# Two feed-forward tiles normalised, rounded and partly turned inside the last batch of the attention ahead of them

**Trace summary.** How to read it: one execution, slowest core, us unless ns; L and a number is a source line. 1 busy time by engine, 2 the same in 40 slices (tenths; PEclk the granted TensorE clock), 3 DMA queues, 4 the chain that set the end, 5 groups by cost and what they waited for, 6 DMA issues and landing times. The chain is left out here.

```text
span 1065.6 us, 20165 instructions
## 1 busy us (share of the span) xinstructions
PE 982.8 (92%) x7516; PEld 774.5 (73%) x7516; DVE 757.1 (71%) x1646; ACT 646.3 (61%) x1700; POOL 325.4 (31%) x381
## 2 busy tenths in 40 slices
PE   5889999998479999888999999999999999999587
PEld 4678888876335555456888888888888888888475
DVE  5768988787369888167677677676777777676366
ACT  4678888777257877455455555455455455555175
POOL 5766677456343340520020020201002020000572
PEclk9899999999889999989999999999999999999899
DMA  7120121000091000530000000000000000000013
GB/s 276 66 109 2 46 86 41 2 2 2 16 302 59 1 2 1 179 99 1 1 21 1 1 21 1 21 1 2 20 2 21 1 1 1 2 1 2 0 41 119
DMA packets 20128, 41.80 MB, mean 39 GB/s; under 512 B 1216, under 2 KB 4544, under 8 KB 19520
## 3 DMA queue, kind: packets, MB, share of 16 engines
q1 hardware_dynamic: 20032, 40.53, 11.5%
HBM read 36.33 MB, written 4.19 MB: 38 GB/s over the span
## 5 line engine op out<-in xcount | busy, mean ns | idle before, releaser
L1479 ACT ACTIVATE c_h<-c_bank_b 128x512 fp32r<-128x512 f32 x64 | 38.2, 597 | 158.5 <-PE c_bank_b L1397 158.5
L650 POOL TENSOR_TENSOR a_probs<-a_probs,a_inv 128x256 f32<-128x256 f32 (+1 forms) x128 | 110.3, 888 | 69.8 <-DVE a_inv L747 69.5
L1493 ACT ACTIVATE probs<-c_score,c_neg_max 128x256 f32<-128x256 f32 x256 | 119.2, 480 | 9.8 <-DVE c_neg_max L1564 9.7
L513 ACT ACTIVATE a_probs<-a_s,a_neg_max 128x128 f32<-128x128 f32 (+1 forms) x256 | 104.2, 435 | 27.6 <-DVE a_neg_max L735 27.2
L1554 DVE TENSOR_TENSOR c_l<-c_bank_b,c_h 128x512 fp32r<-128x512 f32 x64 | 44.3, 691 | 104.6 <-ACT c_h L1479 104.6
L44 PE MATMUL c_acc<-VO_h,c_l 128*128 128x512 f32 x256 | 101.2, 396 | 1.9 <-DVE c_l L1554 1.9
L1484 ACT ACTIVATE c_pT_h<-c_turn 128x512 fp32r<-128x512 f32 x128 | 69.6, 596 | 50.2 <-PE c_turn L1387 50.2
L45 PE MATMUL c_acc<-VO_l,c_h 128*128 128x512 f32 x256 | 100.0, 391 | 0.0
L46 PE MATMUL c_acc<-VO_h,c_h 128*128 128x512 f32 x256 | 99.9, 390 | 0.0
L1237 POOL TENSOR_TENSOR c_ctx_raw<-c_ctx_raw,c_table 128x1024 f32<-128x1024 f32 x8 | 19.0, 2381 | 229.1 <-PE c_bank_b L1397 212.3
L1564 DVE TENSOR_REDUCE c_neg_max<-c_score 128x2 f32<-128x512 f32 x128 | 81.7, 680 | 0.8
(11 more groups left out here) (246 smaller groups left out, 2928.3 us busy)
## 6 DMA issues: line engine op xcount, KB each, us to landing
w_raw<-in_w SPq DMA_DIRECT2D x8, 1024.0 KB, 5.5
wq<-in_wq SPq DMA_DIRECT2D x1, 4096.0 KB, 22.8
c_ctx_raw<-in_ctx SPq DMA_DIRECT2D x8, 512.0 KB, 3.5
wo<-in_wo SPq DMA_DIRECT2D x1, 4096.0 KB, 13.9
out<-g_x SPq DMA_DIRECT2D x16, 256.0 KB, 2.0
g_x<-in_x SPq DMA_DIRECT2D x7, 512.0 KB, 6.9
wq_raw<-in_wq SPq DMA_DIRECT2D x4, 256.0 KB, 5.0
a_ctx_raw<-in_ctxT SPq DMA_DIRECT2D x8, 128.0 KB, 3.0
```

The source lines that it names most:

```text
L513: last = act.activation(probs[i % 2][:, 2 * pair + j, at], s[:, 2 * pair + j, at], ACT.Exp, bias=neg_max[:, pair, q, j:j + 1], accum_out=s ...
L650: last = pool.tensor_tensor(p, p, inv[:, pair, q, :].unsqueeze(2).broadcast_to([P, 2, (q + 1) * P]), ALU.mult)
L1493: last = act.activation(probs[p % 2][:, i, :], score[h][:, t, :], ACT.Exp, bias=neg_max[:, i:i + 1], accum_out=sums[:, i:i + 1])
```

**Old kernel.**

- median of 3 runs: 1076.05 us (1071.77 to 1076.82)
- profiled execution, time: 1067.52 us
- its span, first to last instruction: 1065.6 us
- PE busy: 982.8 us (92%)
- DVE busy: 757.1 us (71%)
- ACT busy: 646.3 us (61%)
- POOL busy: 325.4 us (31%)
- mean granted clock of TensorE: 0.976

**Computes.**

```python
x = x + _L0_xattn_ref(_layernorm(x), ctx_512, Wq, Wkv_expand, Wout)
x = x + _L0_ffn_ref(_layernorm(x), W1, W2)
...
def _act_quant(x):
    scale = 127.0 / clip(max(abs(x), axis=-1), 1e-05)
    return clip(round(x * scale), -128, 127) / scale
h = silu(_act_quant(x) @ _weight_quant(W1).T)      # 512 -> 2048
return _act_quant(h) @ _weight_quant(W2).T         # 2048 -> 512
```

**Change tried.**

`END0` gets one more piece, `xt0`, between `pv3'` and `out0'`. In the last batch POOL normalises tiles 0 and 1 into `y` (`early_tokens`) ahead of `normalise(7, 3)`; DVE rounds tile 0 (`quantise_early_tokens(0)`) ahead of `split_c(7, 2)` and tile 1 behind `split_c(7, 3)`; PE turns tile 0 in `xt0`, and ACT copies it to `early_xqT` behind its last `split_c`. The results lie in store units that the attention no longer uses.

The statistics of the last batch (`new_stats(7)` on DVE) and POOL's `feed_forward_deviations(7)` leave the attention. DVE now takes them first thing in the feed-forward block (`measure_last_tiles`), and POOL makes their `rstd` in front of tile 8. The feed-forward loop begins at t = -2: `up` of tile 0 reads `early_xqT` without a wait, tile 1's transposes read `early_xq[1]`, and POOL and DVE begin with tile 2; the counts of the semaphores are shifted accordingly.

```diff
           ["S3", "lnt0+", "lnt1+", "v1", "pv1", "proj3", "T2"]]
-END0 = ["pv2'", "T3'", "pv3'", "out0'", "out1'"]
+END0 = ["pv2'", "T3'", "pv3'", "xt0", "out0'", "out1'"]
 MEANS0 = {(2, 1): ["S1", "pv3'", "proj1", "out0'", "mean0", "T0"], (5, 2): ["S2", "v0", "out1'", "pv0", "mean1", "proj2", "T1"]}
...
                 own = b + (1 if kind in ("proj", "v") or "~" in x else 0) + (2 if "+" in x else 0) - (1 if "'" in x else 0)
+                if kind == "xt":
+                    own = 0
                 if not 0 <= own < B:
...
-def layer0_attention(nc, io, X, mv, rstd, ident, identb, store, w1, w2, w_mean):
+def layer0_attention(nc, io, X, mv, rstd, ident, identb, store, w1, w2, w_mean, early):
     SCALE = float(HD0) ** -0.5
...
         y = store.place("y0", 26, [P, TPB, D])
+        early_xq, early_xqT, early_s1 = early
+        early_yr = store.place("early_yr", 27, [P, D])
+        early_amax, early_unit, early_scale = (m.sb(n, [P, TPB]) for n in ("early_amax", "early_unit", "early_scale"))
+        early_y_ready, early_quant, early_turned = m.sem("early_y_ready"), m.sem("early_quant"), m.sem("early_turned")
         yT_h = m.sb("yT_h0", [P, DC, S], F32R)[:], store.place("a_yT_h1", 19, [P, DC, S], F32R)
...
+                def turn_early_tokens(out):
+                    pe.wait_ge(early_quant, 1)
+                    for c in range(DC):
+                        last = pe.transpose(out[:, 0:D // 2].bitcast(BF16)[:, c * P:(c + 1) * P], early_xq[0][:, c * P:(c + 1) * P],
+                                            identb[:, :])
+                    last.then_inc(early_turned, 1)
...
                         add_sums(i, out)
+                    elif kind == "xt":
+                        turn_early_tokens(out)
                     else:
...
                 split_c(B - 1, 3)
+                act.wait_ge(early_turned, 1)
+                act.activation(early_xqT.rearrange("p c t -> p (c t)"),
+                               work[bank_of["xt", 0, 0]][:, 0:D // 2].bitcast(BF16), ACT.Copy)
...
+                def early_tokens():
+                    pool.wait_ge(y_turned, TILES)
+                    for i in range(TPB):
+                        pool.tensor_scalar(y[:, i, :], X[:, i, :], mv[:, i, 0:1], rstd[:, i:i + 1], ALU.subtract, ALU.mult
+                                           ).then_inc(early_y_ready, 1)
...
                         normalise_y(b + 3, 1)
+                    if b == B - 1:
+                        early_tokens()
                     normalise(b, 3)
...
                         feed_forward_deviations(b - 1)
-                feed_forward_deviations(B - 1)
...
                         measure(7)
+                def quantise_early_tokens(i):
+                    one = slice(i, i + 1)
+                    dve.wait_ge(early_y_ready, i + 1)
+                    dve.tensor_reduce(early_amax[:, one], y[:, i, :], AX.X, ALU.max, apply_absolute_value=True)
+                    dve.drain()
+                    dve.tensor_scalar(early_unit[:, one], early_amax[:, one], 1e-5, 1.0 / 127.0, ALU.max, ALU.mult)
+                    dve.drain()
+                    dve.reciprocal(early_scale[:, one], early_unit[:, one])
+                    dve.tensor_scalar(early_s1[:, one], early_unit[:, one], w_mean[:, 0:1], None, ALU.mult)
+                    dve.drain()
+                    dve.tensor_scalar(early_yr, y[:, i, :], early_scale[:, one], MAGIC, ALU.mult, ALU.add)
+                    dve.drain()
+                    dve.tensor_scalar(early_xq[i], early_yr, -MAGIC, 127.0, ALU.add, ALU.min).then_inc(early_quant, 1)
...
                 copy_probs(B - 1, 2)
+                quantise_early_tokens(0)
                 split_c(B - 1, 2)
...
                 split_c(B - 1, 3)
+                quantise_early_tokens(1)
                 add_output(B - 1, 0)
                 add_output(B - 1, 1)
-                new_stats(B - 1)
-def layer0_feed_forward(nc, io, X, mv, rstd, identb, w1, w2, mean, ahead, ahead_in):
+def layer0_feed_forward(nc, io, X, mv, rstd, identb, w1, w2, mean, early, ahead, ahead_in):
     with Memory(nc, "b") as m:
...
         xqT = m.sb("xqT", [P, DC, P], BF16)
-        s1, s2 = m.sb("s1", [P, 2]), m.sb("s2", [P, 2])
+        early_xq, early_xqT, s1 = early
+        EARLY = TPB
+        s2, var, sq, power = m.sb("s2", [P, 2]), m.sb("var", [P, TPB]), m.sb("sq", [P, TPB]), m.sb("power", [P, TPB])
+        last_stats, remeasured = m.sb("last_stats", [P, TPB, 6]), m.sem("remeasured")
         h = [m.sb(f"h{i}", [P, F]) for i in range(2)]
...
-            for t in range(-3, TILES):
+            for t in range(-2, TILES):
                 step(t, t % 2)
...
                     if has(t, 2):
-                        pe.wait_ge(x_copied, t + 3)
+                        tokens = xqT if t + 2 > 0 else early_xqT
+                        if t + 2 > 0:
+                            pe.wait_ge(x_copied, t + 2)
                         for n in range(4):
...
                             for c in range(DC):
-                                last = pe.matmul(up[:, n * D:(n + 1) * D], xqT[:, c, :], w1[:, c, n * D:(n + 1) * D],
+                                last = pe.matmul(up[:, n * D:(n + 1) * D], tokens[:, c, :], w1[:, c, n * D:(n + 1) * D],
                                                  start=c == 0, stop=c == DC - 1)
...
                     if has(t, 3):
-                        pe.wait_ge(x_quant, t + 4)
-                        after(pe, x_copied, t + 3)
+                        rounded = xq[1 - par] if t + 3 >= EARLY else early_xq[t + 3]
+                        after(pe, x_quant, t + 4 - EARLY)
+                        after(pe, x_copied, t + 2)
                         for c in range(DC):
-                            last = pe.transpose(xT[:, c, :], xq[1 - par][:, c * P:(c + 1) * P], identb[:, :])
+                            last = pe.transpose(xT[:, c, :], rounded[:, c * P:(c + 1) * P], identb[:, :])
                         last.then_inc(x_turned, 1)
...
                     if has(t, 3):
-                        act.wait_ge(x_turned, t + 4)
+                        act.wait_ge(x_turned, t + 3)
                         act.activation(xqT[:], xT[:], ACT.Copy).then_inc(x_copied, 1)
...
             def _(pool):
-                for t in range(TILES):
-                    after(pool, x_quant, t - 1)
+                pool.memset(power[:, :], -0.5)
+                for t in range(EARLY, TILES):
+                    if t == TILES // 2:
+                        pool.wait_ge(remeasured, 1)
+                        pool_deviations(pool, mv, rstd, var, sq, power, slice(TILES - TPB, TILES))
+                    after(pool, x_quant, t - 1 - EARLY)
                     pool.tensor_scalar(y[t % 2][:, :], X[:, t, :], mv[:, t, 0:1], rstd[:, t:t + 1], ALU.subtract, ALU.mult
...
                 def quantise_tokens(t, par):
-                    after(dve, x_turned, t - 1)
-                    dve.wait_ge(y_ready, t + 1)
+                    if t >= 2 * EARLY:
+                        dve.wait_ge(x_turned, t - 2)
+                    dve.wait_ge(y_ready, t + 1 - EARLY)
                     dve.tensor_reduce(amax[:, 0:1], y[par][:, :], AX.X, ALU.max, apply_absolute_value=True)
...
                         scale_hidden(t + 1, 1 - par)
-                    if has(t, 3):
+                    if t + 3 >= EARLY and has(t, 3):
                         quantise_tokens(t + 3, 1 - par)
...
                         new_stats(t - 1)
+                def measure_last_tiles():
+                    for i in range(TPB):
+                        dve.bn_stats(last_stats[:, i, :], X[:, TILES - TPB + i, :])
+                    dve.drain()
+                    for i in range(TPB):
+                        last = dve.bn_aggr(mv[:, TILES - TPB + i, :], last_stats[:, i, :])
+                    last.then_inc(remeasured, 1)
+                measure_last_tiles()
                 all_steps(dve, step)
...
         ahead_in = g.sem("ahead_in")
+        early = ([store.place(f"early_xq{i}", 3, [P, 3, D], BF16)[:, i, :] for i in range(TPB)],
+                 store.place("early_xqT", 3, [P, 3, DC, P], BF16)[:, 2, :, :], g.sb("early_s1", [P, TPB]))
...
         expert_in = g.sem("expert_in")
-        layer0_attention(nc, io, X, mv, rstd, ident, identb, store, w1, w2, w_mean)
-        layer0_feed_forward(nc, io, X, mv, rstd, identb, w1, w2, w_mean, ahead, ahead_in)
+        layer0_attention(nc, io, X, mv, rstd, ident, identb, store, w1, w2, w_mean, early)
+        layer0_feed_forward(nc, io, X, mv, rstd, identb, w1, w2, w_mean, early, ahead, ahead_in)
         layer1_attention(nc, io, X, mv, rstd, ident, store, ahead, ahead_in, expert_raw, expert_in)
...
```

**Predicted.** PE, 92% busy, was taken as the bound, with its stall at the seam ahead of the feed-forward loop. 12.2 us from the seam, covers costing 0, off the median 1076.05 gave 1063.8, range 1059.5 to 1069.5.

**Outcome.** New time over old: 0.9869, so faster.

The change makes the kernel faster: the medians are 1075.87 us before and 1060.45 us after, 15.4 apart, each over 4 runs. The ratio is 0.9869 with a 95% interval of 0.9835 to 0.9903, so between 10.4 and 17.8 us. The forecast was 1063.8 in a range of 1059.5 to 1069.5, a gain of 12.2, which lies inside this interval.

What follows compares the result with a forecast made beforehand.

Steps and rivals of the forecast that it cites:

- The seam: Between the attention's last addition and the first hidden maximum: the mark moves from 302.44 to about 290.2, winning 12.2 us.
- The covers of the attention: In the attention's last batch, idle time hides the added work on POOL, DVE, PE and ACT; covers 0.4 to 0.8.
- POOL's two tiles: Two normalisings ahead of normalise(7, 3), 2.08 each; slot 3's multiplications start 0.45 late; cost 0, range 0 to 1.1.
- The 278.34: Taken as the end of split_c(7, 3), where DVE's rounding of tile 1 starts, lasting to 281.15; cover 0.4.
- The early transposes: PE's four bf16 transposes xt0, 0.4 to 0.6, fall into its 1.05 idle before 278.50; cost 0, or 0.6.
- the wait that the prediction worked out for it by the rule: DVE weight rounding meeting POOL's second new tile would wait until 270.6, still ahead of the copy at 271.60; nothing moves.
- The tile loop: Feed-forward loop: PE fills it, 8.0 us a tile; it keeps its length, and moved statistics and deviations are hidden.
- The stage's last instruction: End of the feed-forward stage: its last instruction at about 424.4 instead of 436.6.
- the item of unknown sign: `up` of tile 2 took 5.20 instead of 3.6 at low clock; 1.6 could be won or lost, taken as unchanged.
- rival (b): The clock doesn't fall at tile 2 of the feed-forward loop: gain 13.8, time 1062.2; chance 19 in 100.
- whatever moves the loop's start moves the end: Feed-forward tile loop: PE is busy all 74.20 us, so the loop keeps its length and its end follows its start.
- the last term of the sum: Before's median is 8.5 above the profiled execution, so the time given is 1076.05 - 12.2 = 1063.8.

Runs made afterwards that it cites:

- e_pool_twice: Changed kernel with two extra POOL normalisings into a spare place ahead of the two early ones; median 1065.8 us.
- e_turn_inside: Changed kernel without the early turn: tile 0 is turned and copied at the opening of the feed-forward block; median 1063.8 us.
- c_before_again: Kernel before, unchanged, profiled a third time; granted clock 0.965, span 1075.1 us.
- e_before_pad: Kernel before plus one unused tensor of two values a partition where the change allocates early_s1; median 1072.9 us, ratio 0.9994.
- e_stats_only: Kernel before with only the last batch's statistics and deviations moved behind the attention; median 1066.3 us.
- e_both_fill: Changed kernel with early_s1 in an unused store piece and 50 unused matmuls before the last batch's pv2; median 1055.8 us, ratio 0.9824.
- e_fill_all: e_both_fill plus unused transposes and matmuls at the feed-forward stage's last tile, its end and layer 1's weight turning; median 1056.0 us.

**Why the prediction was right, and where it was off.**

**The seam: right to 0.02.** Expected 5.14 from the end of the last addition to the first hidden maximum, measured 286.94 to 292.06 = 5.12, and 5.12 again in the second profile. Each piece is there: the block opens 0.33 behind the addition, the product takes 3.61, the SiLU and DVE follow. The table load is over before it is needed. 17.38 became 5.12: 12.26 won, as summed. The 17.38 are those of the two profiles of before at 0.976; in the later one, at 0.965, the same piece took 18.24, and the change is worth 13.12 there, so a part of the agreement to 0.02 is the choice of the execution.

**The covers of the attention: right, with one size off.** POOL's two tiles took 4.57 instead of 4.14, the first of them beside DVE's weight rounding; slot 3's multiplications started 0.75 late and ended 275.11, 0.32 late against before (273.75, shifted by the 1.04 by which this execution ran later), and PE didn't wait for them. DVE rounded tile 0 in 2.68, and the next copy still waited 1.71 for PE; behind tile 1 DVE waited 0.62 for the first output. (The 278.34 from which the prediction counts tile 1 stands in no row of it; in the trace `split_c(7, 3)` starts at 277.92 and takes 0.42, so it is right.) The early transposes left 0.64 of their gap. `e_pool_twice` shows that the cover was real and thin, `e_turn_inside` that the turn costs next to nothing where it was put. The 0.84 by which the first profile's attention ended later is low clock: the slow transposes and value products last longer (1.97 and 1.06 us in the rows above), in the second profile it is 0.09. Profiles without any early work have the same long end, 13.62 in `c_before_again` and `e_before_pad` and 13.65 in `e_stats_only`.

POOL's 0.43 are half of the 0.9 by which the loop's row is longer than those of the attention, and all of it lies in the first tile, 2.51 against 2.07 for the second. By the rule of the Trainium skill that the prediction cites (page "SBUF — State Buffer", section "SBUF: two separate sides") the pair is one of the named kind, a GpSimd instruction beside a DVE instruction with two SBUF inputs. The trace agrees for the first tile, where DVE's rounding took 0.92 from 267.03. It doesn't for the second: DVE's rounding of the same form, from 271.04, lies wholly inside that tile (269.9 to 271.97), took 0.72, and neither was held up. So the wait that the prediction worked out for it by the rule, to the second tile's end, didn't come.

**The tile loop: right.** From the 3rd to the 16th hidden maximum 104.30 in every kernel of this study (307.19 to 411.49 in the changed one). The moved statistics and deviations don't show there. The stage's last instruction, forecast at about 424.4, starts at 426.35 in the first profile and at 423.82 in the second.

**The third `up` product: the item of unknown sign.** Taken as unchanged, it won 1.57 in the changed kernel's profiles, since the clock didn't fall there, as rival (b) has it. But this goes with the execution and not with the change: the third maximum comes 15.12 behind the first in `c_before_again`, `e_stats_only` and `e_before_pad` too, and 16.7 behind it in `e_pool_twice`, `e_both_fill` and `e_fill_all`, which have the early start.

**The step that failed** is one of the first sentences: whatever moves the loop's start moves the end. That holds for the feed-forward loop. For the rest of the kernel it left out two terms: the buffer that the change adds moves layer 1's addresses (+2.35, in no row of before), and the thin stretches behind, whose clock differs from execution to execution. And the last term of the sum, that the median's 8.5 above the profiled execution is common to both kernels, was mis-sized. Before's executions mostly lose some eight us beyond its best one, at a lower clock; the changed kernel's nine lie within 4.6 us of each other. Against the profile near before's median the account of the two profiles closes: -13.12 at the seam, -1.83 in the start, -2.95 in the last stretch, +2.34 in layer 1, 0.06 in the rest, together -15.5, and the medians say 15.4. That it closes with the medians so well is partly luck: the start's 1.83 is in work that the change doesn't touch, and its length differs from profile to profile of both kernels. The forecast of 12.2 was the seam alone. The measured time fell into its range, 1 us from the lower end, because +2.34 and -4.8 partly cancel, and the forecast had neither: the seam's mechanism was right, and the agreement of the medians beyond it is luck.

**What to carry to other kernels.**

Work that waits behind a stage only because it is written there can be moved into the idle time of the stage ahead; sum its cover engine by engine, as thin as 0.6 us, and the gain at that place can be forecast closely, here to 0.1 against two profiles of before and 0.9 against the third. But compare stretches between marks that both kernels have, not spans, before saying where a gain went: here 6, 12 and 15 us were all true of the same change. And put a small new buffer behind the ones that a full engine reads, or check that their addresses stay.

**What the runs showed of the hardware.**

Two values a partition more in front of layer 1's buffers made PE's matmuls there 0.5% slower (489.78 to 492.12 for 63 contexts, the same to 0.05 in eight profiles with the old layout and six with the new), at a granted clock of 1.00 in both.

PE's clock fell in stretches with waits and stood at 1.2 GHz where the work was then on the path: the same kernel took 1067.7 us at a mean clock of 0.976 and 1077.5 at 0.965. Fifty small matmuls, 2.96 us in an idle wait of 4.6, kept it at 2.4, and the stretch took 11.90 instead of 12.95 and 13.70.

POOL's normalising of a 128x512 tile took 2.07 to 2.09 alone and 2.51 where it began beside a weight rounding of DVE (0.92); with the same rounding (0.72) wholly inside the next tile, that tile took 2.07.
